# First norm of a metaformer block: moved from the token layout on VectorE to the channel layout on TensorE

**Profile.** One profiled execution on the slowest core, in us unless ns is written; L12 is line 12 of the kernel. 1 busy time (PEld: TensorE's weight loads), 2 busy tenths in 40 slices (PEclk: granted clock), 3 DMA queues, 4 the chain that ended last, 5 costly groups with the idle time before them and its releaser, 6 DMA issues.

```text
span 173.9 us, 2151 instructions
## 1 busy us (share of the span) xinstructions
PE 128.0 (74%) x647; PEld 60.5 (35%) x653; DVE 126.0 (72%) x209; ACT 81.6 (47%) x143; POOL 96.0 (55%) x81
## 2 busy tenths in 40 slices
PE   6756924699776979689887648989954472999990
PEld 2225613376556967223313213232311101222210
DVE  0799979986744379918934999845579999488861
ACT  3445544225541227969667140679461423444410
POOL 4042799916971009992690023659352585288970
PEclk9995696557997899969999996999999755799999
DMA  5998000000000000000079969107988801310122
GB/s 132 356 442 384 8 0 0 2 0 0 4 0 0 0 6 0 0 0 0 2 165 204 205 158 207 43 15 171 207 199 199 196 19 45 128 69 33 41 74 110
DMA packets 5786, 16.62 MB, mean 96 GB/s; under 512 B 1424, under 2 KB 1424, under 8 KB 5648
## 3 DMA queue, kind: packets, MB, share of 16 engines
q1 hardware_dynamic: 5776, 16.50, 33.8%
HBM read 5.74 MB, written 2.10 MB: 45 GB/s over the span
## 4 chain that ended last, share of the span: by engine, by line
DVE 38%; PE 32%; ACT 13%; issue 7%; POOL 6%; DMA 2%; POOLq 0%; DVEq 0%; ACTq 0%
PE ps L982 8%; PE ps L972 6%; PE ps L807 5%; POOL work L412 4%; PE ps L773 3%; DVE work L1098 3%; DVE lr L1104 3%; DVE tri L1209 2%; PE ps L758 2%; ACT w L648 2%; DVE tk L1353 2%; DVE stats L1180 2%; DMA xk<-in_x_k 2%; DVE stats L1064 2%; DVE xk L1215 2%
## 5 line engine op out<-in xcount | busy, mean ns | idle before, releaser
L412 POOL TENSOR_TENSOR work<-work,late_sb 128x512 f32<-128x512 f32 x16 | 20.6, 1303 | 10.6 <-ACT work L553 10.6
L972 PE MATMUL ps<-w3F,selb 128*128 128x512 bf16 x60 | 18.8, 416 | 10.2 <-ACT w3F L654 7.3
L773 PE MATMUL ps<-w1m,work 64*128 64x256 f32 x128 | 22.0, 500 | 1.5 <-DVE w1m L1125 0.8
L662 ACT ACTIVATE wcopy<-ps 128x512 f32<-128x512 f32 x24 | 13.7, 607 | 15.4 <-PE ps L972 15.4
L453 POOL TENSOR_TENSOR xi<-xi,xk 128x512 f32<-128x512 f32 x6 | 8.9, 1490 | 20.7 <-DVE xk L1215 20.7
L773 PEld LDWEIGHTS ps<-w1m,work 64*128 64x128 f32 x128 | 15.7, 250 | 6.0 <-issue 1.7
L1104 DVE TENSOR_TENSOR lr<-ps,work 128x512 f32<-128x512 f32 x16 | 10.9, 689 | 7.5 <-POOL work L412 7.3
L972 PEld LDWEIGHTS ps<-w3F,selb 128*128 128x128 bf16 x64 | 5.3, 100 | 28.8 <-ACT w3F L654 7.8
L440 POOL TENSOR_TENSOR work<-tri,stats 128x512 f32<-128x512 f32 x8 | 8.2, 1047 | 12.7 <-DVE stats L1186 12.3
L758 PE MATMUL ps<-early_sb,work 128*128 128x128 f32 x32 | 7.0, 358 | 10.6 <-DVE lr L1104 8.0
L553 ACT ACTIVATE work<-ps 128x512 f32<-128x512 f32 x16 | 9.4, 595 | 8.3 <-PE ps L773 8.3
(11 more groups left out here) (130 smaller groups left out, 280.3 us busy)
## 6 DMA issues: line engine op xcount, KB each, us to landing
lr<-triF SPq DMA_DIRECT2D x32, 128.0 KB, 2.3
xi<-in_x_F SPq DMA_DIRECT2D x1, 2048.0 KB, 13.8
tri<-triF SPq DMA_DIRECT2D x16, 128.0 KB, 2.3
xk<-triF SPq DMA_DIRECT2D x16, 128.0 KB, 2.3
out<-xi SPq DMA_DIRECT2D x8, 256.0 KB, 2.1
xk<-in_x_k SPq DMA_DIRECT2D x4, 256.0 KB, 5.5
xk<-in_x_k SPq DMA_DIRECT2D x2, 512.0 KB, 7.2
late_sb<-in_late SPq DMA_DIRECT2D x1, 998.0 KB, 9.6
```

The costliest lines, as they stand in the source:

```text
L412: pool.tensor_tensor(v, v, m, ALU.mult).then_inc(s_gm, 1)
L662: act.activation(wcopy[:, a * W:(a + 1) * W], ps[:, HELD + POOL_N[a] % 4, :], ACT.Copy)\
L773: m = pe.matmul(ps[:, 4 * slot + 2 * p + b, q % 2 * 2 * F1:(q % 2 + 1) * 2 * F1], fring[rows, slot * W + q * P:slot * W + (q + 1) * P], w1 ...
L972: pe.matmul(ps[:, HELD + n % 4, :], selb[:, n * P:(n + 1) * P], col(w3F, g), start=True, stop=True).then_inc(s_wb, 1)
```

**Old kernel.**

- median of three executions: 177.22 us (175.25 to 177.84)
- the profiled execution: 175.67 us, its span 173.9 us
- busy: PE, DVE, POOL, ACT: 128.0, 126.0, 96.0, 81.6 us
- mean granted TensorE clock of full speed: 0.872

**Reference program.**

```python
z = layernorm(layernorm(x)) * ln1_w + ln1_b         # the two norms over channels, one after the other
g = sigmoid(z @ gate_w.T + gate_b)                  # 64 columns
proj = (z @ lrp_w.T + lrp_b) * mask[..., None] * g  # 64 columns
left, right = split(proj, 2, axis=-1)
tri = einsum('bikc,bjkc->bijc', left, right)
go = sigmoid(tri @ og_w.T + og_b)
x = x + tri + go * (layernorm(tri) * ln2_w + ln2_b) @ op_w.T + go * out_bias
t = x.reshape(tokens, 32)                           # then a mixture of experts:
top two of softmax(layernorm(t) @ router_w + router_b) weigh 8 expert matrices; t + their sum
```

**Change tried.** x is loaded once, in the channel layout, in eight pieces of a group each, straight into `xi`. For each group PE multiplies by `centre`, ACT squares the PSUM bank into `triF`, and DVE copies the centred bank into `xk` (`z_copied`). The copy multiplies by a column and adds another, which set channel 0 to 1: the centred channels sum to zero, so channel 0 carries nothing that the others do not, and its row serves for the bias. In two halves of four groups, PE averages the squares, ACT takes the root of the 128 x 512 variances (both norms folded in one), PE turns it, DVE inverts 64 numbers of it, PE turns it back, ACT copies it, PE spreads it over the channels, and DVE scales `xk` in place (`normalised`). `xk` is then the operand of `project`. There are no transposes of x, no sums or refinements on DVE, no centring on POOL.

The 16 units have two banks each in turn (`unit_bank`, four pairs); `project(u)` waits for the multiplication on DVE of unit u - 4 alone. The first four units wait instead until the spread roots in their banks have been read. The clearing of `w3` and `w4in` stand ahead of the units on POOL. Rows and columns are permuted on the host (`by_half`), so the store of `tri` takes two instructions per bank instead of one, and the operands of the products change sides. On DVE `tri_root(0)` moves ahead of the last two `tri_sum`, and DVE takes the copies of groups 6 and 7 to `triF` from ACT. Two of the 11 matmuls at the start that only warm the engine go.

```diff
-WARM = 11
+WARM = 9
...
-        BY_VECTOR = [1, 3]
+        BY_VECTOR = [1, 3, 6, 7]
...
+        def unit_bank(u):
+            return 2 * (u % 4)
...
-            for n in range(len(PIECES)):
-                sp.dma_start(piece(xk, n, C), piece(x_k, n, C)).then_inc(s_xk[n], 16)
-                if n == 0:
-                    sp.dma_start(early_sb[:, :], early).then_inc(s_early, 16)
+            sp.dma_start(head_sb[:, :], head).then_inc(s_head, 16)
+            for g in range(G):
+                sp.dma_start(col(xi, g), col(x_F, g)).then_inc(s_x[g], 16)
+                if g == 2:
+                    sp.dma_start(norm_sb[:, :], norm).then_inc(s_norm, 16)
+            sp.dma_start(early_sb[:, :], early).then_inc(s_early, 16)
             sp.dma_start(late_sb[:, :], late).then_inc(s_late, 16)
-            sp.dma_start(xi[:, :], x_F).then_inc(s_xi, 16)
...
+            def x_square(g):
+
+                act.wait_ge(s_az, g + 1)
+                act.activation(col(triF, g), ps[:, g % 4, :], ACT.Square).then_inc(s_asq, 1)
...
+            for g in range(6):
+                x_square(g)
+            x_std(0)
+            x_square(6)
+            x_square(7)
 
             act.wait_ge(s_early, 16)
             act.activation(w1in[:, :], ecp("w1"), ACT.Identity, scale=ecp("ln1_w")).then_inc(s_lnb, 1)
...
+            act.activation(lnb[:, :], ecp("first"), ACT.Identity, scale=ecp("ln1_b")).then_inc(s_lnb, 1)
+            x_root_copy(0)
+            x_std(1)
+            load_gates()
+            x_root_copy(1)
+            for u in range(2 * G):
+                gate(u)
...
+            def centre_x(g):
+
+                if g == 0:
+                    pe.wait_ge(s_head, 16)
+                pe.wait_ge(s_x[g], 16)
+                if g >= 4:
+                    pe.wait_ge(s_azc, g - 3)
+                pe.matmul(ps[:, g % 4, :], centre, col(xi, g), start=True, stop=True).then_inc(s_az, 1)
...
+            def first_weights():
+
+                pe.wait_ge(s_lnb, 2)
+                pe.matmul(ps[:, W1_BANK, :], ecp("against_first"), w1in[:, :], start=True, stop=False)
+                pe.matmul(ps[:, W1_BANK, :], lnb[:, :], ecp("w1"), start=False, stop=True).then_inc(s_brow, 1)
+
+            def project(u):
+
+                if u < 4:
+                    pe.wait_ge(s_xn, 2 * u + 2)
+                else:
+                    pe.wait_ge(s_lr, u - 3)
...
+            for g in range(6):
+                centre_x(g)
+            x_variance(0)
+            centre_x(6)
+            centre_x(7)
+            x_turn_std(0)
+            first_weights()
+            x_turn_root(0)
+            x_variance(1)
+            x_spread(0)
+            x_turn_std(1)
+            pe.wait_ge(s_w1, 1)
+            x_turn_root(1)
+            project(0)
+            x_spread(1)
+            for u in range(1, 2 * G):
+                project(u)
...
+            def z_copied(g):
+
+                if g == 0:
+                    dve.wait_ge(s_head, 16)
+                dve.wait_ge(s_asq, g + 1)
+                dve.tensor_scalar(col(xk, g), ps[:, g % 4, :], hcp("z_scale"), hcp("z_bias"), ALU.mult,
+                                  ALU.add).then_inc(s_azc, 1)
...
+            def normalised(g):
+
+                dve.wait_ge(s_arb, g // HG + 1)
+                dve.wait_ge(s_azc, g + 1)
+                dve.tensor_tensor(col(xk, g), ps[:, spread_bank(g), :], col(xk, g), ALU.mult).then_inc(s_xn, 1)
...
+            for g in range(G):
+                z_copied(g)
+            x_root(0)
+
+            dve.wait_ge(s_brow, 1)
+            dve.tensor_tensor(w1[:, :], ps[:, W1_BANK, :], ecp("b1"), ALU.add).then_inc(s_w1, 1)
+            normalised(0)
+            x_root(1)
+            for g in range(1, G):
+                normalised(g)
+            for u in range(2 * G):
+                gated(u)
...
-                dve.tensor_copy(grid(tri[:, :])[:, :, 4 * b:4 * b + 4],
-                                ps[:, b, :].rearrange("p (c j) -> p j c", c=4)).then_inc(s_trd, 1)
+                for to, product in zip(tri_channels(b), product_channels(b)):
+                    dve.tensor_copy(to, product).then_inc(s_trd, 1)
...
             tri_mean(2)
+            tri_root(0)
+            triF_copy(6)
+            triF_copy(7)
             tri_sum(6)
             tri_sum(7)
             tri_mean(3)
-            tri_root(0)
```

More of the change, by code:

```diff
@@ L319, in between @@
-        def between(eng, start, before, first, after):
-            start()
-            with eng.Fori(1, G // 2 - 1) as turn:
-                for n in range(2):
-                    before(turn * 2 + n, n)
-                    first(turn * 2 + (n + 1), 1 - n)
-                    after(turn * 2 + n, n)
-            before(G - 2, 0)
-            first(G - 1, 1)
-            after(G - 2, 0)
-            before(G - 1, 1)
-            after(G - 1, 1)
-        HN = N // 2
-        def piece(tile, n, inner=1):
-            g, count = PIECES[n]
-            return tile[:, g * JG * inner:(g + count) * JG * inner]
@@ L674, in _ @@
             tri_std(0)
[L675 to L676 removed]
+            triF_copy(4)
+            triF_copy(5)
             root_copy(0)
```

448 lines of the change are left out of this document (172 added, 276 removed).

**After the run.** The edit saved 5.8% of the run time.

The changed kernel takes **165.29 us** (median of 4 runs, 164.55 to 168.32) where the kernel before took 176.24 beside it (175.25 to 177.84): a ratio of 0.942, interval 0.937 to 0.948. The profiled execution took 164.55 us, its span is 162.7 us at a granted clock of 0.936; before it was 173.9 at 0.872. The span shrank by 11.2 us.

The account below looks back on a forecast made before the run. The first stage was taken as bound by waits, not one engine's load; after the change by PE's chain and fourteen masks on POOL. -7.1 + 0.2 - 1.9 = -8.8 us gave 166.9 profiled; 1.1 added for spread: 168.0, range 164 to 173.

Parts of the forecast that it names:

- the first rival: Whole kernel: the forecast itself, 168 us; 164.5 with products and centring at full clock, 170.5 with bounds against it; chance 0.58.
- First stage, -7.1: Span's start to the products: new PE chain, then fourteen masks on end; products start at 46.55 instead of 53.63 us.
- POOL sets the pace: Units of the first stage: from mask 2 on, masks follow without gaps at 1.25 us each, fourteen from 28.25 to 45.75.
- The third rival: First stage: masks set the pace but at the longest earlier time, 1.72 us; 174.6 us, no change; chance 0.07.
- the second: First stage: PE's clock falls to half after the wait at 15 us; time 171 to 172 us; chance 0.22.
- the fifth rival: First stage: clock stays at half from the first centring; products start near 70, time about 191 us; chance 0.04.
- The products, kept at 9.04: Products on PE behind the first stage: length taken as unchanged, 9.04 us; a full clock there only as a bound.
- The loads: Start of the first stage: loads of x and constants hidden, with a microsecond to spare or more.
- Store, +0.2: Store behind the products: two instructions per bank, only the last bank on the path; 0.2 us more, bounds 0.1 and 0.4.
- Root, -1.9: Second norm: earlier inversion on DVE and two copies fewer on ACT; 1.9 us less, bounds 0 and -2.0.
- The fourth rival: Second norm: the moved root does nothing, as late sums push POOL's closings back as much; 170 us; chance 0.09.
- The rest, 0: Everything behind the second norm's root: same order, moves with it, no change in length.

Follow-up runs that it names:

- a_root_only: Changed kernel with root 0 of the second norm inverted early, but copies of groups 4 to 7 all on ACT as before: 167.54 us.
- a_clear_among: Changed kernel with the clearing of `w3` and the small weight product put back on POOL between masks 7 and 8: 170.79 us.
- a_no_mask: Changed kernel with POOL's sixteen masks left out, DVE taking the sigmoids unmasked: 157.02 us, ratio 0.896.
- a_old_root: Changed kernel with the second norm as before: root 0 inverted behind the last two sums, ACT copying groups 4 to 7: 168.19 us, ratio 0.959.
- a_weights_between: Changed kernel with PE's weight matmuls put behind the second average of squares and the return of root 0: 166.15 us.
- a_no_warm: Changed kernel without the nine warm matmuls at the start: 167.84 us.
- a_dve_masks: Changed kernel with every fourth mask (units 3, 7, 11, 15) made by DVE instead of POOL: 165.76 us.
- b_new_root: Kernel before with only the second norm's part: root 0 inverted ahead of the last two sums, DVE copying groups 6 and 7: 175.25 us against 176.21.
- c_both: Changed kernel with the second average of squares ahead of the weight matmuls and eleven warm matmuls ahead of the products: 164.99 us, ratio 0.929.
- c_tail: Changed kernel with the second average ahead of the weight matmuls, eleven warm matmuls before the products and ten more in the tail: 164.35 us.
- b_warm_products: Kernel before with six matmuls that only keep PE busy, put in the gap ahead of the 32 products: 174.36 us against 176.21.

**Why the prediction was right, and where its sizes were off.**

The forecast was 168.0 us with a range of 164 to 173; the time is 165.29. The direction and both mechanisms held. The profiled execution came out 2.35 us under the 166.9 that the sum gave it. One slip is in the first rival: its 164.5 follows from 166.9 by 1.6 for the products and 0.8 for the centring, and from the 168 beside which it stands it would be 165.6. The steps, one by one:

- **First stage, -7.1: measured -8.68.** The chain ran in the order that the prediction wrote and was early at every mark. The last square ended at 14.14 us (14.9), unit 0 started at 21.49 (22.65), the first mask at 23.35 (24.6), the last mask ended at 44.17 (45.75). Of the 1.6 us, 0.8 lie ahead of the last square: I let the first centring run at half speed, 1.7 us, but its square began 1.09 after its start and the next ones 0.86 apart, so it ran at full. That is luck of this execution: in a_root_only, with the same start, the first square began 1.95 after the centring, so there it ran at half. DVE's copy took 0.81 where I took 0.69, and kept pace. Another 0.4 come from handovers on the chain that I had rounded up, and 0.3 from masks at 1.23 where I took 1.25.
- **POOL sets the pace: right, and the firmest part.** From the first mask to the products it took between 21.59 and 21.63 us in all eight kernels that keep POOL's sixteen masks in one row, whatever came ahead. a_clear_among adds 4.1 us of work there and gets 4.0; a_no_mask takes the masks out and gets 5.37. The third rival (masks at 1.72 us) is out: the longest is 1277 ns.
- **The unit on PE, 1.05 us, was too dear:** 0.86 to 0.91 unhindered. It changed nothing, since the mask was longer.
- **The clock in the first stage, the second and the fifth rival: neither came.** The row at 14 to 15 us shows PE idle at a granted clock of 1.00, and it stays there up to the products. The rule of the Trainium skill, "TensorE: Matmul & The Clock Gate", "Part 4: PE-mode transpose", by which transposes don't count as activity, spoke against the change; here four sets of transposes and a wait of 1.15 us did not lower the clock. But other matmuls stand between them, and no run has a stretch of transposes alone, so the rule itself isn't tested. The prediction read the clock's fall at 13.8 us and its rise at 20.75 off the means in the earlier trace rows; in windows of 0.1 us of the kernel before it fell at 13.7 and rose at 20.5.
- **The products, kept at 9.04: they took 7.41.** This is the largest single miss, and the prediction had it only as a bound. It isn't the change's own gain. Of the kernels with the first stage of after and no fillers, the products took 7.4 us in a_old_root, a_clear_among, a_no_mask and after, but 9.0 us in a_weights_between, a_no_warm and a_dve_masks, with the same 64 matmuls behind the same wait. With fillers in that wait they took 7.40 to 7.42 in all three kernels tried, one of them the kernel before; with one profile each that is a hint, not proof. So 1.63 us of the 11.2 hang on where a half-rate stretch happens to fall, and here the profile of after was lucky: in no other kernel with its first stage did both the products and the output gates run without one (7.41 and 3.60).
- **The loads: not hidden with a microsecond to spare.** The landing time of a piece is 4.5 us from issue, and I had counted rates only. In the kernel after no centring lost time that the marks show, but with the same loads one waited 0.71 us in a_clear_among, 0.49 in a_dve_masks and 0.27 in a_no_mask.
- **Store, +0.2: measured +0.06.** The transposes of the last bank started 0.94 us behind the products' end where they started 0.88 behind it; the two copies took 0.76 together and the one before 0.69.
- **Root, -1.9: measured -1.87** in the copy, -2.15 in the average of squares with the second norm's part alone (b_new_root). What the prediction had as late next did come late: POOL's third centring waited 1.19 us for the sums of groups 6 and 7. The average of squares moved by its full 2.1 all the same. The fourth rival is out by a_old_root and b_new_root together.
- **The rest, 0: measured +1.19**, in code that the change leaves alone. The same stretch took 83.99 to 86.52 us over all the kernels. The windows of the tail for the kernel after:

```profile
76.47:162.70 86.23, 63.53 (x325) 19.22 (x330) 62.58 (x94) 36.80 (x66) 44.01 (x34) 0.88 0.50 123
```

and for a_no_mask, with the same instructions in it:

```profile
72.31:156.30 83.99, 60.62 (x325) 18.65 (x330) 62.43 (x94) 36.69 (x66) 43.96 (x34) 0.92 0.52 128
```

DVE, ACT and POOL have the same work to 0.2 us; PE has 2.9 us more busy time at 0.88 than at 0.92. So the tail's length goes with the granted clock: three kernels at 0.92 took 83.99 to 84.08. It isn't set by the mean alone, since c_both took 84.96 and a_weights_between 86.52 at 0.88, and c_tail, with its fillers, 85.43 at 0.92. Why one execution gets 0.88 and the next 0.92 stays open; c_tail shows only that fillers in one wait of 3 us don't settle it.

**What to carry to other kernels.**

When a stage has waits on every engine, look for the one that could run without a gap if all else came early: here sixteen masks of 1.23 us, and the gain was what stood between them. After that, work put on that engine costs its full length (4.0 us for 4.1 in a_clear_among), and the next bound lies 0.3 us a unit below. Work taken off it earns less than its length when it lands ahead of other work in another engine's order (0.43 us for 4.9 in a_dve_masks). Compare kernels by marks within the profile, not by times alone: half-rate stretches move from run to run and add or hide one to three microseconds in places that an edit doesn't touch.

**What the runs showed of the hardware.**

- The first warm matmuls take 0.444 us for 512 columns, as those of c_tail do at a granted clock of 0.50 (0.445), so they run at 1.2 GHz, while the clock row in the profile's page reads 9 and the windows 1.00. In a_no_warm the first centring took 2.05 us, with the clock row at 9 there too; so at a program's start the durations tell the clock and the row doesn't.
- Half rate costs by place: the same 64 products took 7.41 or 9.04 us, the same eight matmuls of the output gates 3.60 or 5.29, the same tail 84.0 or 86.5.
- Matmuls put into a wait ran at the full clock in b_warm_products (five in 1.24 us). Where the clock had already fallen they ran at half themselves: ten in 4.45 us in c_tail, at a granted clock of 0.50 there.
- A DVE multiplication of 128 x 512 with both operands in SBUF took 681 ns or, against POOL's masks, 1365; POOL's mask took 1265, or up to 1719 against DVE's.
